# Cross-attention over queries: scores by row halves, and a softmax sum in two steps on two engines

**Profile.** One profiled execution on the slowest core, in us unless ns is written; L12 is line 12 of the kernel. 1 busy time (PEld: TensorE's weight loads), 2 busy tenths in 40 slices (PEclk: granted clock), 3 DMA queues, 4 the chain that ended last, 5 costly groups with the idle time before them and its releaser, 6 DMA issues. The chain is left out here.

```text
span 1666.6 us, 35965 instructions
## 1 busy us (share of the span) xinstructions
PE 1458.3 (88%) x10148; PEld 1070.5 (64%) x10148; DVE 1202.9 (72%) x2957; ACT 878.1 (53%) x2756; POOL 677.9 (41%) x885
## 2 busy tenths in 40 slices
PE   2899999877699978999999845658999999999998
PEld 1455555467599866777777412246777777777775
DVE  5598989887100036888888667857888889788888
ACT  1355555422133325666666322348777677667665
POOL 0255554400300042333333375306666556556564
PEclk8899999987899989999999865558999999999999
DMA  2121211021345321222222000033000000000000
GB/s 80 61 64 63 63 63 61 31 70 45 130 151 155 121 72 53 59 60 58 59 57 58 7 1 0 0 114 115 3 3 4 2 2 4 2 2 2 4 2 4
DMA packets 102379, 79.38 MB, mean 48 GB/s; under 512 B 9860, under 2 KB 98648, under 8 KB 102168
## 3 DMA queue, kind: packets, MB, share of 16 engines
q1 hardware_dynamic: 81142, 57.35, 12.1%
q10 hardware_dynamic: 19618, 18.00, 3.2%
q0 software_dynamic: 1536, 3.15, 0.7%
HBM read 48.71 MB, written 12.78 MB: 37 GB/s over the span
## 5 line engine op out<-in xcount | busy, mean ns | idle before, releaser
L1889 ACT ACTIVATE f_scaled<-psum,f_gate 128x128 f32<-128x128 f32 x1024 | 279.6, 389 | 63.1 <-DVE f_gate L2008 33.0
L2042 DVE SCALAR_TENSOR_TENSOR f_acc<-psum,f_gate,f_acc 128x128 f32<-128x128 f32 x960 | 259.5, 342 | 34.6 <-PE psum L1789 33.7
L1935 POOL TENSOR_TENSOR consts<-f_scaled 128x512 f32<-128x512 f32 x128 | 166.3, 1300 | 201.6 <-ACT f_scaled L1889 199.6
L1421 ACT ACTIVATE d_prob<-d_prob,d_ntop 128x257 f32<-128x257 f32 x256 | 128.1, 502 | 106.4 <-DVE d_ntop L1359 104.1
L1287 PE MATMUL psum<-ctx_all,d_qbd 128*128 (+1 forms) x512 | 127.9, 394 | 7.0 <-DMA d_mask_rows<-mask_dram 6.0
L555 PE MATMUL psum<-a_qbd,a_kT 128*128 128x512 f32 x256 | 124.6, 609 | 0.8 <-ACT a_kT L653 0.7
L1354 DVE TENSOR_TENSOR d_prob<-psum,d_mask_rows 128x514 f32<-128x514 f32 x128 | 88.2, 689 | 48.7 <-PE psum L1287 48.3
L1787 PE MATMUL psum<-f_w_hi,f_xs_lo 128*128 128x512 f32 x256 | 115.2, 450 | 4.5 <-ACT f_scaled L1889 3.9
L1787 PE MATMUL psum<-f_w_hi,f_cT_lo 128*128 128x512 f32 x256 | 115.2, 450 | 1.2 <-DVE f_acc L2042 0.8
L1287 PEld LDWEIGHTS psum<-ctx_all,d_qbd 128*128 128x128 f32 x512 | 93.9, 193 | 28.4 <-issue 9.3
L670 ACT ACTIVATE a_prob<-a_prob 128x1024 f32<-128x1024 f32 x64 | 67.6, 1057 | 77.5 <-DVE a_prob L621 77.4
(11 more groups left out here) (301 smaller groups left out, 3402.3 us busy)
## 6 DMA issues: line engine op xcount, KB each, us to landing
ctx_all<-a_ctxT ACTq DMA_DIRECT2D x64, 129.5 KB, 2.0
p_ctxT<-ctx_all SPq DMA_DIRECT2D x64, 129.5 KB, 2.0
d_mask_rows<-mask_dram SPq DMA_DIRECT2D x64, 128.5 KB
a_ctx_in<-in_ctx SPq DMA_DIRECT2D x64, 128.0 KB, 2.1
v_dram<-p_v ACTq DMA_DIRECT2D x64, 128.0 KB, 2.3
c_w<-in_L_ffn_W SPq DMA_DIRECT2D x32, 256.0 KB
d_v<-v_dram SPq DMA_DIRECT2D x64, 128.0 KB
wall<-in_L_ffn_v_w SPq DMA_DIRECT2D x4, 512.0 KB, 4.1
```

The source lines that it names most:

```text
L1421: ins = nc.scalar.activation(prob[:, j % 2, g, :], prob[:, j % 2, g, :], ACT.Exp, bias=ntop[:, j % 2, g:g + 1], accum_out=total[:, j % 2, ...
L1889: a = nc.scalar.activation(scaled[:, (k - VL) % 2, e, :], psum[:, V_BANK + f, FP * (e % 4):FP * (e % 4 + 1)], ACT.Copy, scale=gate[:, (k - ...
L1935: nc.gpsimd.tensor_tensor(half, scaled[:, c, 0:4, :], scaled[:, c, 4:8, :], ALU.add).then_inc(v_half, 1)
L2042: ins = nc.vector.scalar_tensor_tensor(acc[:, e % 4], part, g, acc[:, e % 4], ALU.mult, ALU.add)
```

**Timings so far.**

| what | value |
|---|---|
| time, median of 3 | 1664.08 us (1663.52 to 1664.09) |
| the profiled execution's span | 1666.6 us |
| mean granted TensorE clock | 0.913 |
| TensorE matmul busy | 1458.3 us (88%) |
| VectorE busy | 1202.9 us (72%) |
| ScalarE busy | 878.1 us (53%) |
| GpSimd busy | 677.9 us (41%) |

**Task.**

```python
# B = 64 samples, L = 32 queries, S = 257 context rows, D = 128, 16 heads of 8
x = x + xattn(layernorm(x), ctx, ctx, Wq, bq, Wk, bk, Wv, bv, Wo, bo)
# per sample and head h, with q, k, v of 8 columns each:
#   score[s, l] = k[s] . q[l] / sqrt(8)
#   p[s, :]     = softmax over l of score[s, :]
#   out[l]      = sum over s of p[s, l] * v[s]
# the heads are joined and multiplied by Wo
```

**Patch.** The 16 heads are kept as two halves of 64 rows (8 heads each). `qbd` has 256 columns in place of 512, with a mask of 8 heads. For each tile of context rows there are two matmuls of 64 rows and 256 columns, one on each half of the rows, each half with a bank of PSUM of its own; the order of (tile, head) in `prob`, `total` and the index of the weighted sum follows. The softmax sum over 32 queries is made in two steps: GpSimd adds the two halves of 16 into a new tile `folded` of two buffers, and VectorE sums 16 in place of 32. The reciprocal writes `inv` in the old order.

```diff
-        qbd = sb("qbd", [PT, 2, NH, L])
+        qbd = sb("qbd", [PT, 2, NH // 2, L])
+        folded = sb("folded", [PT, 2, SF * NH, L // 2])
...
+        ROWS = PT // 2
+        RH = NH // 2
+        def by_token(a):
+            return a.rearrange("p (r t h) -> p t r h", r=2, t=SF)
+        def head_at(t, g):
+            return SF * RH * (g // 2) + RH * t + HG * (g % 2)
... (GpSimd)
                             nc.gpsimd.tensor_tensor(
-                                qbd[:, (j - KV) % 2], qT[:, bass.ds(n * L, L)].unsqueeze(1).broadcast_to([PT, NH, L]),
-                                cst["head16"].unsqueeze(2).broadcast_to([PT, NH, L]), ALU.mult).then_inc(qbd_done, 1)
+                                qbd[:, (j - KV) % 2], qT[:, bass.ds(n * L, L)].unsqueeze(1).broadcast_to([PT, RH, L]),
+                                cst["head8"].unsqueeze(2).broadcast_to([PT, RH, L]), ALU.mult).then_inc(qbd_done, 1)
... (after vz of the same step)
+                        if live(i, j, SC + 1):
+                            n = TPB * i + j - SC - 1
+                            c = (j - SC - 1) % 4
+                            pool.wait_ge(exp_done, n + 1)
+                            wait_count(pool, total_done, n - 1)
+                            nc.gpsimd.tensor_tensor(folded[:, c % 2], prob[:, c, :, 0:L // 2], prob[:, c, :, L // 2:L],
+                                                    ALU.add).then_inc(folded_done, 1)
... (TensorE)
+                            c = (j - SC) % 2
                             for t in range(SF):
-                                mm = nc.tensor.matmul(psum[:, 2 * ((j - SC) % 2) + t, :],
-                                                      kT[:, (j - SC) % 2, PT * t:PT * (t + 1)],
-                                                      qbd[:, (j - SC) % 2], start=True, stop=True)
+                                for r in range(2):
+                                    rows = slice(ROWS * r, ROWS * (r + 1))
+                                    mm = nc.tensor.matmul(
+                                        psum[:, 2 * c + r, RH * L * t:RH * L * (t + 1)],
+                                        kT[rows, c, PT * t:PT * (t + 1)], qbd[rows, c], start=True, stop=True,
+                                        tile_position=(ROWS * r, 0))
...
-                                        prob[:, c, NH * t + HG * g:NH * t + HG * (g + 1), :],
+                                        prob[:, c, head_at(t, g):head_at(t, g) + HG, :],
... (VectorE: the sum stood ahead of the subtraction, now behind it)
-                        if live(i, j, SC + 1):
-                            m = n - SC - 1
-                            c = (j - SC - 1) % 4
-                            dve.wait_ge(exp_done, m + 1)
-                            nc.vector.tensor_reduce(total[:, c % 2], prob[:, c], AX_X, ALU.add).then_inc(total_done, 1)
...
+                            dve.wait_ge(folded_done, m + 1)
+                            nc.vector.tensor_reduce(total[:, c], folded[:, c], AX_X, ALU.add).then_inc(total_done, 1)
                             dve.wait_ge(total_done, m + 1)
                             wait_count(dve, vz_done, m - 1)
-                            nc.vector.reciprocal(inv[:, c], total[:, c]).then_inc(inv_done, 1)
+                            nc.vector.reciprocal(inv[:, c].rearrange("p (t r h) -> p t r h", t=SF, r=2),
+                                                 by_token(total[:, c])).then_inc(inv_done, 1)
```

More of the change, by code:

```diff
@@ L45 @@
 FP = 128
-CONST_PARTS = [("ident", 128), ("head16", 16), ("head4", 4), ("upto", 128), ("ones", 128), ("head32", 32),
+CONST_PARTS = [("ident", 128), ("head16", 16), ("head4", 4), ("head8", 8), ("upto", 128), ("ones", 128), ("head32", 32),
                ("spread", 4 * 128),
@@ L66, in shape_constants @@
     c["head4"] = ((p[:, None] // DH) % HG == np.arange(HG)[None, :])
+    c["head8"] = ((p[:, None] // DH) % (NH // 2) == np.arange(NH // 2)[None, :])
     c["upto"] = (p[:, None] <= p[None, :])
@@ L472, in cross_attention_over_queries @@
         (turned, left_put, ctxT_kept, kT_kept, v_done, v_kept, qbd_done, s_done, top_done, sub_done, exp_done,
-         total_done, inv_done, vz_done, pv_done, attn_kept, pairs_done, heads_done, summed_done, o_done, x_done) = map(sem, (
+         folded_done, total_done, inv_done, vz_done, pv_done, attn_kept, pairs_done, heads_done, summed_done, o_done, x_done) = map(sem, (
              "turned", "left_put", "ctxT_kept", "kT_kept", "v_done", "v_kept", "qbd_done", "s_done",
-             "top_done", "sub_done", "exp_done", "total_done", "inv_done", "vz_done", "pv_done", "attn_kept",
+             "top_done", "sub_done", "exp_done", "folded_done", "total_done", "inv_done", "vz_done", "pv_done", "attn_kept",
              "pairs_done", "heads_done", "summed_done", "o_done", "x_done"))
-        scores = [psum[:, 0:2, :].rearrange("p t (h l) -> p (t h) l", l=L),
-                  psum[:, 2:4, :].rearrange("p t (h l) -> p (t h) l", l=L)]
+        scores = [psum[:, 0:2, :].rearrange("p r (h l) -> p (r h) l", l=L),
+                  psum[:, 2:4, :].rearrange("p r (h l) -> p (r h) l", l=L)]
+        ROWS = PT // 2
[4 more added lines that the diff above has]
+            return SF * RH * (g // 2) + RH * t + HG * (g % 2)
         T_BANK, KV_BANK, O_BANK, A_BANK = 4, 5, 6, 7
```

**Outcome.** The kernel now needs 2.2% less time.

The changed kernel takes 1629.56 us (median of 4 runs, 1627.97 to 1630.14) against 1664.09 us of the kernel before in the same comparison: a ratio of 0.9776, 95% interval 0.9758 to 0.9794. It is faster by 34.5 us. The predicted time was 1621 us.

What follows compares the result with a forecast made beforehand. The prediction took TensorE to bound the cross-attention loop: 4.17 us a sample falling to 3.5 gains 0.67 us for some 64 samples, 43 us, with later stages untouched. It gave 1621 us, range 1603 to 1643.

Steps and rivals of the forecast that it cites:

- What set the pace: Cross-attention loop, about 70 to 330 us: TensorE sets the pace at 4.17 us a sample, 1.92 of it scores.
- That the halves run together: Score matmuls: the two row halves overlap as the weighted sum's tiles do; full overlap saves 0.9 us, 0.7 taken off.
- an imperfect start of each pair: Score matmuls in row halves: the reason for taking off 0.7 us a sample in place of 0.9.
- a circle of waits through GpSimd: Loop: addition, sum, reciprocal, scaled values, next addition take about 3.0 us with little slack; so 3.5 us kept, not 3.3.
- The step that failed: Loop on TensorE: about 3.5 us a sample left from 4.17, gaining 0.67 us for some 64 samples, 43 us.
- VectorE must follow: Loop on VectorE: softmax sum falls from 1.21 to about 0.6 us, so it needs 3.1 us a sample plus waits.
- GpSimd's bill: Loop on GpSimd: from 2.14 us a sample, query spread saves about 0.5, addition costs about 1.3; 2.95 us, below TensorE.

**Why the prediction was right on the direction and 8.6 us too low on the time.**

**What set the pace.** The prediction held that TensorE, and within it the score matmuls, bound the loop. That is the cause of the outcome, and it was shown. The kernel went from 1664.09 to 1629.56 us, a ratio of 0.9776 to the kernel before; with the scores as row halves and the softmax sum left whole on VectorE the kernel took 1634.35 us, ratio 0.981; with the sum in two steps and the old scores it took 1664.47 us, ratio 0.9994. The row halves bring nearly all of the 34.5 us, the sum in two steps by itself nothing. TensorE is busy for 120 of 120 us in the loop after, as before.

**That the halves run together.** It was argued from the 32-column tiles of the weighted sum. The trace shows it: eight passes of 256 columns start in four pairs, the last three 0.216 us apart, and the stretch of the scores falls from 1.76 to 1.07 us. The prediction took 0.7 us off the scores and not the 0.9 of a full overlap, and 0.69 came off. The size was right, but in part by luck: the reasons given for the 0.2 us were an imperfect start of each pair and a circle of waits through GpSimd. The pairs start within 6 ns, and the circle did not bind. The 0.2 us lie at the first pair, 0.32 us ahead of the second, and at the last, 0.31 us ahead of the next group, where 0.216 would do.

**The step that failed** is what was said to be left of TensorE's time, about 3.5 us a sample, and with it a gain of 0.67 us a sample or 43 us in all. It measured 3.70 us a sample, against 4.21 before (the prediction's 4.17 came from counting 36 samples in 150 us): 0.51 us gained in place of 0.67, 33 us for 64 samples. The sum took the saving of the scores alone and left their neighbours at their old size. But the matmuls on both sides use the whole array, and at each change of the array's shape the next weights were not loaded ahead: the transposes in front went from 0.27 to 0.37 us and the key projection behind from 0.53 to 0.63, together 0.18 us in the mean of the loop, which the prediction put at nothing. The kernel before had two such changes a sample, on either side of the weighted sum; the changed kernel has four. The bias matmul (three rows, bfloat16) shows the same sign on both of its sides, its load and its first matmul starting together, but in every kernel here alike, so that it is left out of these counts.

That this is a price of each change, of about 0.19 us, three other orders of the same matmuls bear out, by the period of a sample:

| order on TensorE | changes of shape | period, us |
|---|---|---|
| scores, then transposes | 3 | 3.61, of it 0.1 a wait for the copied keys |
| the changed kernel: transposes, then scores | 4 | 3.70 |
| scores, transposes, scores | 5 | 4.00, of it 0.1 a wait for the copied keys |
| transpose, scores, transpose, scores | 6 | 4.07 |

Without the wait the four are 3.51, 3.70, 3.90 and 4.07. The Trainium skill, "TensorEngine Tiling (Array Packing)", section Key Properties, states that changing the tiling mode drains the engine. The trace agrees: behind the scores the next load comes 0.31 us after the last pair's start, where the pairs follow at 0.216, and it starts together with its matmul, where before the load came 0.42 us ahead.

**VectorE must follow.** The prediction held that VectorE had to be relieved. It did not have to: with the whole sum on it, VectorE was busy for 118.6 of 120 us and the period was 3.71 us, the same. This is a near thing: 118.6 us are 3.66 us a sample, so at the predicted 3.5 us of TensorE it would have been VectorE's turn. Moving the first level of the sum to GpSimd bought slack in this loop and no time. The whole kernel differs by 4.8 us (1634.35 and 1629.56 us), yet in the traces the next stage's matmuls begin at 314.4 and 314.2 us, so those microseconds arise later; their cause stays open.

**GpSimd's bill** was sized well: the addition takes 1.29 us (1.3 predicted), the spread of the queries falls by 0.43 (0.5 predicted), and GpSimd is busy 95.4 us of 120, 33 samples, 2.9 us a sample (2.95 predicted). The circle through the addition, the sum, the reciprocal and the scaled values, for which the prediction kept 3.5 us instead of 3.3, did not bind: without the addition the period was the same.

**What to carry to other kernels.**

Where TensorE sets the pace and an operand is block-diagonal, splitting the contraction into row halves removes columns. Whether another engine must be relieved first, its busy time a sample tells: here VectorE's 3.66 us just fitted under 3.70. Price the split with its neighbours: read start to start from the matmul ahead to the matmul behind, and add the price of each change of the array's shape. Put matmuls of one shape next to each other (with the scores ahead of the transposes the period fell by 0.09 us, though the time, 1629.14 us, does not stand out from 1629.56), and before moving work from one engine to another, test each half of such a change alone.

**What the runs showed of the hardware that was not expected.**

- With the four score matmuls issued half by half, both tiles of the upper rows ahead of the lower rows, the passes still ran as four pairs, the last three 0.216 us apart, the second of a pair 13 ns behind the first (6 ns when the halves alternate), and the time was the same (1630.26 and 1629.56 us). The Trainium skill, "TensorE: Matmul & The Clock Gate", section Part 3, states that matmuls start and end strictly in program order. The records name no half, but two passes at a time can hardly sit on the same rows. On that reading TensorE did not wait for the earlier matmuls of the busy half, the measurement differs from the page, and the measurement decides here; which pass sat on which rows is not shown.
- In the orders with more changes of shape the clock rose later. With transposes and scores in alternation the granted clock was 0.50, the level of 1.2 GHz, still at 80 to 85 us; in the changed kernel it was 0.86 at 60 to 65 us; TensorE was busy for nearly all of either stretch. The rise came at about 86 us there, at 76 with the transposes between the scores, and between 57 and 64 us in the other six kernels. From the first transpose to the last weighted sum the first of these loops took 33.1 us longer than the changed kernel's, and the second 25.0. Their periods account for 0.37 x 64 = 24 and 0.30 x 64 = 19 us. The rest, 9 and 6 us, goes with the 24 and 15 us more that they spent at the lower level. This is argued from one profiled execution of each; why the order moves the rise is not shown.
